# Routing weights transposed by VectorE instead of TensorE, stores on two queues, shared multiplies moved late

### What is the reference?

```python
x = x + _L0_ffn_ref(_L0_cond_ref(x, itok_B_1_198, L0_cond_weights), ...)
...
logits = x @ gate_w.T
topv, topi = jax.lax.top_k(logits, TOP_K)
rw = jax.nn.softmax(topv.astype(jnp.float32), axis=-1).astype(x.dtype)
W = jnp.zeros((N, E), x.dtype).at[jnp.arange(N)[:, None], topi].set(rw)
gu = jnp.einsum('nh,eih->nei', x, gu_w)
gate, up = (gu[..., :I], gu[..., I:])
inter = jax.nn.silu(gate) * up
inter_w = inter * W[:, :, None]
out = jnp.einsum('nei,ehi->nh', inter_w, dp_w)
sh_inter = jax.nn.silu(x @ sh_gate_w.T) * (x @ sh_up_w.T)
sh_out = sh_inter @ sh_down_w.T
sh_g = jax.nn.sigmoid(x @ sh_gate1_w.T)
out = out + sh_g * sh_out
```

### What does the change do?

`route` is padded with zeros from 65 to 96 columns (GpSimd, once). VectorE transposes it in blocks of 32x32, one instruction a half, right behind `router_normalise`. That leaves expert 32g+e of tokens 128b+32q+t at partition 32q+e, so each half is stored by four DMAs, one for each q, two issued by SP and two by ScalarE; in DRAM, and so in the broadcast rows, a half's tokens stand in the order q, b, t, and GpSimd's multiplies read them back through a rearranged pattern. The TensorE transposes and ScalarE's copies are gone. SP loads pair 2's weights of half 0 ahead of the store of half 1. The shared expert's two multiplies on GpSimd move from iteration 0 to iteration 14.

```diff
@@ -41,7 +41,7 @@
     AX = mybir.AxisListType
 
 
-    routing_dram = nc.dram_tensor("routing_dram", (EXPERTS + 1, TOKENS), f32, kind="Internal").ap()
+    routing_dram = nc.dram_tensor("routing_dram", (96, TOKENS), f32, kind="Internal").ap()
 
 
     PIECES = [(0, 0, slice(0, HALF)), (0, 1, slice(0, HALF)), (1, 0, slice(HALF, TOKENS)),
@@ -95,9 +95,9 @@
         small = sb("small", [128, 2, 4 * TOP + 4])
         denom = sb("denom", [128, 2, 8])
         recip = sb("recip", [128, 2, 8])
-        route = sb("route", [128, BLOCKS, EXPERTS + 1])
+        route = sb("route", [128, BLOCKS, 96])
+        route_u = sb("route_u", [128, 2, 3, 128])
         logit_t = sb("logit_t", [LOGITS, HALF])
-        route_t = sb("route_t", [EXPERTS + 1, TOKENS])
         ident = sb("ident", [128, 128])
 
         gu_raw = sb("gu_raw", [128, 2, KC * 256])
@@ -152,9 +152,9 @@
         shifted_ready = sem("shifted_ready")
         exp_ready = sem("exp_ready")
         route_ready = sem("route_ready")
-        route_t_ps_ready = sem("route_t_ps_ready")
-        route_t_ready = sem("route_t_ready")
-        route_out = sem("route_out")
+        route_pad = sem("route_pad")
+        route_turned = sem("route_turned")
+        route_out = [sem(f"route_out{h}") for h in range(2)]
         gu_hi_ready = sem("gu_hi_ready")
         gu_ready = sem("gu_ready")
         dp_hi_ready = sem("dp_hi_ready")
@@ -195,6 +195,12 @@
             return copy(out, turned[rows, :, g, :].rearrange("c d g q -> c g q d"))
 
 
+        def turned_quarter(half, q):
+
+            at = slice(half * HALF + 128 * q, half * HALF + 128 * q + 128)
+            return (routing_dram[:, at].rearrange("(g e) x -> e g x", g=3),
+                    route_u[32 * q:32 * q + 32, half, :, :])
+
         @block.sync
         def _(sp):
             sp.dma_start(itok_sb[:, :], itok).then_inc(itok_in, 16)
@@ -237,9 +243,9 @@
             load_dp(2, 0)
 
             def store_route(half):
-                n = slice(half * HALF, (half + 1) * HALF)
-                sp.wait_ge(route_t_ready, half + 1)
-                sp.dma_start(routing_dram[:, n], route_t[:, n]).then_inc(route_out, 16)
+                sp.wait_ge(route_turned, half + 1)
+                for q in range(2):
+                    sp.dma_start(*turned_quarter(half, q)).then_inc(route_out[half], 16)
 
             def load_route(p, s, n, arrived):
 
@@ -250,11 +256,11 @@
 
             halves = [slice(0, HALF), slice(HALF, TOKENS)]
             store_route(0)
-            sp.wait_ge(route_out, 16)
+            sp.wait_ge(route_out[0], 64)
             load_route(0, 0, halves[0], route_first_in[0][0])
+            load_route(1, 1, halves[0], route_first_in[1][0])
             store_route(1)
-            load_route(1, 1, halves[0], route_first_in[1][0])
-            sp.wait_ge(route_out, 32)
+            sp.wait_ge(route_out[1], 64)
             load_route(0, 0, halves[1], route_first_in[0][1])
             load_route(1, 1, halves[1], route_first_in[1][1])
             sp.dma_start(sh_route_bc[:, :], routing_dram[EXPERTS:EXPERTS + 1, :].to_broadcast([INNER, TOKENS])
@@ -306,6 +312,7 @@
             pool.wait_ge(ident_step, 1)
             pool.affine_select(out=ident[:, :], in_=ident[:, :], compare_op=ALU.not_equal, fill=1.0,
                                base=0, pattern=[[-1, 128]], channel_multiplier=1).then_inc(ident_step, 1)
+            pool.memset(route[:, :, EXPERTS + 1:], 0.0).then_inc(route_pad, 1)
             pool.wait_ge(table_row_ready, 1)
             pool.indirect_dma_start(
                 out=gathered[:, :], out_offset=None, in_=cond_w,
@@ -321,21 +328,28 @@
                     pool.wait_ge(route_first_in[s][half], 32)
                 elif half == 0:
                     pool.wait_ge(route_in[s], i * 32)
-                pool.tensor_tensor(inter[:, j, :], inter[:, j, :],
-                                   route_bc[:, s, half * HALF:(half + 1) * HALF], ALU.mult
-                                   ).then_inc(weighted, 1)
+                value = inter[:, j, :].rearrange("p (b q t) -> p b q t", b=4, q=4)
+                pool.tensor_tensor(value, value,
+                                   route_bc[:, s, half * HALF:(half + 1) * HALF].rearrange(
+                                       "p (q b t) -> p b q t", b=4, q=4), ALU.mult).then_inc(weighted, 1)
 
             for j in range(SLOTS):
                 weight(0, j, True)
-            pool.wait_ge(sh_route_in, 16)
-            for half in range(2):
-                pool.wait_ge(sh_gated, half + 1)
-                pool.tensor_tensor(sh_inter[:, half, :], sh_inter[:, half, :],
-                                   sh_route_bc[:, half * HALF:(half + 1) * HALF], ALU.mult
-                                   ).then_inc(sh_weighted, 1)
-            with pool.Fori(1, PAIRS // 2) as i:
+            with pool.Fori(1, PAIRS // 2 - 2) as i:
                 for j in range(SLOTS):
                     weight(i, j, False)
+            pool.wait_ge(sh_route_in, 16)
+            for j in range(SLOTS):
+                weight(PAIRS // 2 - 2, j, False)
+                if j % 2 == 1:
+                    half = j // 2
+                    pool.wait_ge(sh_gated, half + 1)
+                    value = sh_inter[:, half, :].rearrange("p (b q t) -> p b q t", b=4, q=4)
+                    pool.tensor_tensor(value, value,
+                                       sh_route_bc[:, half * HALF:(half + 1) * HALF].rearrange(
+                                           "p (q b t) -> p b q t", b=4, q=4), ALU.mult).then_inc(sh_weighted, 1)
+            for j in range(SLOTS):
+                weight(PAIRS // 2 - 1, j, False)
 
 
         @block.scalar
@@ -391,10 +405,11 @@
                 act.wait_ge(logit_t_ps_ready, 1)
                 act.activation(logit_t[:, :], acc[0:LOGITS, 1, :], ACT.Copy).then_inc(logit_t_ready, 1)
 
-            def route_t_copy(half):
-                act.wait_ge(route_t_ps_ready, half + 1)
-                act.activation(route_t[:, half * HALF:(half + 1) * HALF], acc[0:EXPERTS + 1, half, :], ACT.Copy
-                               ).then_inc(route_t_ready, 1)
+            def store_route(half):
+
+                act.wait_ge(route_turned, half + 1)
+                for q in range(2, 4):
+                    act.dma_start(*turned_quarter(half, q)).then_inc(route_out[half], 16)
 
             def router_exp(half):
 
@@ -432,12 +447,12 @@
             router_exp(0)
             silu(0, 0, True)
             silu(0, 1, True)
-            route_t_copy(0)
+            store_route(0)
             split_gu(1, 0, False)
             silu(0, 2, True)
             router_exp(1)
             silu(0, 3, True)
-            route_t_copy(1)
+            store_route(1)
             shared_silu(0)
             shared_silu(1)
             shared_split_dp()
@@ -581,6 +596,14 @@
                                   recip[:, half, 0:4].rearrange("p (b e) -> p b e", e=1)
                                   .to_broadcast([128, 4, EXPERTS]), ALU.mult).then_inc(route_ready, 1)
 
+            def route_turn(half):
+
+                dve.wait_ge(route_pad, 1)
+                dve.wait_ge(route_ready, 2 * half + 2)
+                dve.transpose(route_u[:, half, :, :].rearrange("p g (b t) -> p b g t", b=4),
+                              route[:, 4 * half:4 * half + 4, :].rearrange("p b (g e) -> p b g e", g=3)
+                              ).then_inc(route_turned, 1)
+
             def shared_split_gu():
                 dve.wait_ge(sh_gu_hi_ready, 1)
                 dve.tensor_tensor(sh_gu_lo[:, :], sh_gu_raw[:, :], sh_gu_hi[:, :].bitcast(f32), ALU.subtract
@@ -612,11 +635,13 @@
             split_dp(0, 0)
             split_dp(0, 1)
             router_normalise(0)
+            route_turn(0)
             gate(0, 0, True)
             gate(0, 1, True)
             router_shift(1)
             gate(0, 2, True)
             router_normalise(1)
+            route_turn(1)
             split_gu(1, 0)
             gate(0, 3, True)
             shared_gate(0)
@@ -716,14 +741,6 @@
                     mm = pe.transpose(acc[:, 3, b * LOGITS:(b + 1) * LOGITS], logit_t[:, b * 128:b * 128 + 128],
                                       ident[0:LOGITS, 0:LOGITS])
                 mm.then_inc(logits_ready, 1)
-
-            def route_transpose(half):
-
-                pe.wait_ge(route_ready, 2 * half + 2)
-                for b in range(4):
-                    mm = pe.transpose(acc[0:EXPERTS + 1, half, b * 128:b * 128 + 128],
-                                      route[:, 4 * half + b, :], ident[:, :])
-                mm.then_inc(route_t_ps_ready, 1)
 
             def product(i, j, part, bank, done):
 
@@ -811,11 +828,9 @@
             logits_transpose()
             product(0, 0, 1, up_ps, up_done)
             gate_up(0, 1, True)
-            route_transpose(0)
             gate_up(0, 2, True)
             gate_up(0, 3, True)
             pe.wait_ge(sh_gu_ready, 1)
-            route_transpose(1)
```

### What did one profiled run look like?

How to read it: one execution, slowest core, us unless ns; L and a number is a source line. 1 busy time by engine, 2 the same in 40 slices (tenths; PEclk the granted TensorE clock), 3 DMA queues, 4 the chain that set the end, 5 groups by cost and what they waited for, 6 DMA issues and landing times.

```text
span 285.4 us, 4477 instructions
## 1 busy us (share of the span) xinstructions
PE 280.4 (98%) x1270; PEld 233.5 (82%) x1270; DVE 168.7 (59%) x263; ACT 112.3 (39%) x221; POOL 109.1 (38%) x75
## 2 busy tenths in 40 slices
PE   7999999999999999999999999999999999999995
PEld 7988888888888888888888888888888888888884
DVE  1698666666555456665545566655545666555673
ACT  2768542344443223444432234444322344443340
POOL 2001395443343344433433444334334443343340
DMA  4831696544333444433344444423444443332203
GB/s 116 279 94 57 166 263 181 130 129 121 90 101 93 110 129 129 129 114 98 79 113 111 129 129 129 120 89 87 108 110 129 129 128 98 112 96 62 74 0 147
DMA packets 17968, 33.55 MB, mean 118 GB/s; under 512 B 2762, under 2 KB 8394, under 8 KB 17964
## 3 DMA queue, kind: packets, MB, share of 16 engines
q1 hardware_dynamic: 17772, 33.24, 41.8%
q0 software_dynamic: 48, 0.13, 0.2%
q10 hardware_dynamic: 144, 0.13, 0.1%
HBM read 32.18 MB, written 1.31 MB: 117 GB/s over the span
## 4 chain that ended last, share of the span: by engine, by line
PE 98%; POOL 0%; issue 0%; DVE 0%; DVEq 0%; POOLq 0%
PE gate_ps L668 11%; PE gate_ps L667 11%; PE gate_ps L666 10%; PE acc L668 10%; PE acc L667 10%; PE acc L666 10%; PE up_ps L667 10%; PE up_ps L666 10%; PE up_ps L668 10%; PE gate_ps L801 2%; PE acc L680 1%; PE up_ps L691 1%; PE acc L700 0%; PE acc L772 0%; PE acc L771 0%; PE acc L724 0%
## 5 line engine op out<-in xcount | busy, mean ns | idle before, releaser
L324 POOL TENSOR_TENSOR inter<-inter,route_bc 128x512 f32<-128x512 f32 x64 | 104.2, 1631 | 162.9 <-DVE inter L527 134.4
L533 DVE TENSOR_TENSOR inter_lo<-inter,inter_hi 128x512 fp32r<-128x512 f32 x64 | 75.3, 1180 | 0.2
L366 ACT ACTIVATE dp_hi<-dp_raw 128x256 fp32r<-128x256 f32 x32 | 13.3, 417 | 150.4 <-PE acc L668 150.4
L518 DVE TENSOR_TENSOR dp_lo<-dp_raw,dp_hi 128x256 fp32r<-128x256 f32 x32 | 14.5, 457 | 91.3 <-ACT dp_hi L366 91.3
L666 PE MATMUL gate_ps<-h_hi,gu_hi 128*128 128x512 f32 x128 | 50.0, 390 | 0.0
L666 PE MATMUL up_ps<-h_hi,gu_hi 128*128 128x512 f32 x128 | 49.9, 390 | 0.0
L668 PE MATMUL gate_ps<-h_hi,gu_lo 128*128 128x512 f32 x128 | 49.9, 390 | 0.0
L667 PE MATMUL gate_ps<-h_lo,gu_hi 128*128 128x512 f32 x128 | 49.9, 390 | 0.0
L667 PE MATMUL up_ps<-h_lo,gu_hi 128*128 128x512 f32 x128 | 49.9, 390 | 0.0
L666 PE MATMUL acc<-inter_hi,dp_hi 128*128 128x512 f32 x128 | 49.9, 390 | 0.0
L667 PE MATMUL acc<-inter_lo,dp_hi 128*128 128x512 f32 x128 | 49.9, 390 | 0.0
(11 more groups left out here) (84 smaller groups left out, 201.1 us busy)
## 6 DMA issues: line engine op xcount, KB each, us to landing
route_bc<-routing_dram SPq DMA_DIRECT2D x60, 256.0 KB, 3.8
gu_raw<-in_gu_w SPq DMA_DIRECT2D x32, 256.0 KB, 3.9
dp_raw<-in_dp_w SPq DMA_DIRECT2D x32, 128.0 KB, 2.0
xt_sb<-in_x_t SPq DMA_DIRECT2D x2, 512.0 KB, 5.2
x_sb<-in_x SPq DMA_DIRECT2D x2, 512.0 KB, 4.0
route_bc<-routing_dram SPq DMA_DIRECT2D x8, 128.0 KB, 2.9
out_t<-out_sb SPq DMA_DIRECT2D x3, 256.0 KB, 2.0
routing_dram<-route_t SPq DMA_DIRECT2D x2, 130.0 KB
```

The lines of the kernel that those rows point to most:

```text
L324: pool.tensor_tensor(inter[:, j, :], inter[:, j, :], route_bc[:, s, half * HALF:(half + 1) * HALF], ALU.mult).then_inc(weighted, 1)
L366: act.activation(dp_hi[:, s, :], dp_raw[:, s, :], ACT.Copy).then_inc(dp_hi_ready, 1)
L518: dve.tensor_tensor(dp_lo[:, s, :], dp_raw[:, s, :], dp_hi[:, s, :].bitcast(f32), ALU.subtract).then_inc(dp_ready, 1)
L533: dve.tensor_tensor(inter_lo[:, j, :], inter[:, j, :], inter_hi[:, j, :].bitcast(f32), ALU.subtract).then_inc(inter_ready, 1)
```

### What were the times without the change?

| what | value |
|---|---|
| time, median of 3 (lowest, highest) | 286.92 us (286.77, 287.01) |
| profiled execution: its own time, its span | 286.89 us, 285.4 us |
| PE busy | 280.4 us, 98% |
| DVE busy | 168.7 us, 59% |
| ACT busy | 112.3 us, 39% |
| POOL busy | 109.1 us, 38% |
| waits of PE listed in the table of waits | 1.7 us, for the identity before the warm-up |
| granted clock, every stretch asked for | 1.00 |

### What was predicted before the run?

The prediction took TensorE, busy for 98% of the span, as the bound. Waits for gate(0, 0) and gate(0, 3) outweighed the removed transposes, a net +0.28: 286.92 + 0.28 = 287.20 us, range 286.40 to 287.80.

### Faster or slower?

The edit hardly moved the run time (+0.47%).

The changed kernel took 288.60 us (median of 16; 287.27 to 289.04) against 287.00 us for the kernel before beside it: ratio 1.0047, 95% interval [1.0038, 1.0056]. The profiled execution took 287.87 us with a span of 286.1 us; before it was 286.89 and 285.4 us. So the span grew by 0.7 us, and the time outside the span from 1.49 to 1.77 us.

The account below looks back on a forecast made before the run.

Parts of the forecast that it names:

- 0.87 us of TensorE's time is taken away: Eight transposes leave TensorE in two groups of four, 0.43 us for the first, the second the same: at most 0.87 us.
- the chain from silu(0, 2): From silu(0, 2) at 22.79 us through two table loads to gate(0, 3), ended 28.09; the second shared product waits for it.
- the transpose in front of gate(0, 0) turns -0.43 into +0.25 us: VectorE's transpose delays gate(0, 0) from 19.88 to 20.50 us, so TensorE's matmul at 21.43 comes at 21.68.
- the stores cost nothing: Off the start, stores, GpSimd multiplies and ScalarE splits cost nothing unless they hold TensorE back.
- The rival: Strongest case for slower: ScalarE's two store issues delay silu(0, 2) or shared silu by 0.6 us, 287.80; chance of slower 0.29.
- the second shared product moves from 28.50 to 28.78 us: Chain to gate(0, 3) moves by 0.25 us, second transpose and gu split ahead of it: 28.78 us, total +0.28.
- The term for the gu split ahead of gate(0, 3): On VectorE, the gu split and second transpose sit ahead of gate(0, 3), within the estimate of 28.78 us.
- 38% busy: GpSimd has idle time later, so late shared multiplies and an earlier second pair should change nothing.
- the rest costs nothing: Later TensorE works without gaps; late shared multiplies and an earlier second pair should change nothing.

### Why was the prediction wrong?

The forecast was 287.20 us, a loss of 0.28, range 286.40 to 287.80; the changed kernel took 288.60 against 287.00 us, at a ratio of 1.0047: a loss of 1.60 us by the medians, 1.35 by the ratio. In what follows, gate(0, j) is VectorE's multiply of slot j of iteration 0 (silu times up), silu(0, j) the ScalarE instruction before it, the gu split VectorE's low part of the next gate and up weights, and the second shared product the TensorE work that waits for gate(0, 3).

**The main cause.** The stores of the routing weights, split over SP's and ScalarE's queues, made most of the loss. With the same kernel and all eight stores issued by SP, the ratio to the kernel before was 1.0007 [0.9996, 1.0017], where the changed kernel had 1.0047 [1.0038, 1.0056] and in a repeat 1.0050 [1.0034, 1.0067]. So about 1.2 of 1.4 us went away with this edit alone. It ran on another chip than the repeat, each beside the kernel before; that the chips differ for this kernel isn't excluded. How the split stores cost the time is shown only in part:

- In some executions they land early enough that GpSimd's first multiply (26.77 to 28.06 us) runs into the gu split, which then took 1.34 instead of 0.65 us. That split stands ahead of gate(0, 3), on which TensorE waits. With GpSimd held back until gate(0, 3), the kernel took 287.76 us, and with gate(0, 3) ahead of the split 287.64, against 288.10 for the changed kernel beside them: 0.34 and 0.46 us less by the medians, 0.63 and 0.72 by the ratios.
- Those two kernels were still 0.7 to 0.95 us above the kernel before, and their profiles show only part of it: TensorE stood where it had before, or 0.23 us behind, and the time outside the span was 0.3 us longer. The rest is in executions longer than the profiled ones; the changed kernel's spans reached 287.2 us, and with all stores on SP seven of ten were 285.2 or 285.3. With GpSimd held back and only one half's stores on ScalarE, the medians were 0.27 and 0.34 us above the kernel before, on a third chip. How this rest arises is open.

Point by point:

- **That 0.87 us of TensorE's time is taken away.** Right as an upper bound. With VectorE's work reordered and all stores on SP, TensorE was 0.39 us ahead of the kernel before at the second shared product, and the kernel took 286.74 us, ratio 0.9984 [0.9974, 0.9994]. There TensorE had to wait for gate(0, 3), which ended at 27.85 us, at the end of the chain from silu(0, 2) that the forecast named.
- **That the transpose in front of gate(0, 0) turns -0.43 into +0.25 us.** Right in the mechanism: the transpose took 0.58 us, gate(0, 0) started at 20.55 (20.50 forecast), and the matmul behind came at 21.65 instead of 21.43 us, +0.22. That the number fits so well is in part luck. TensorE resumed at 21.34 us (21.45 forecast), and its next matmul came 0.31 us later, not 0.23; these two errors nearly cancel.
- **That the stores cost nothing, or at worst 0.6 us by delaying silu(0, 2), 287.80 us in all.** This step failed, and it is the main one. The sum has no term for the stores, and they made about 1.2 us. The rival named ScalarE's queue, but priced it too low and by one path only. In the profile after, silu(0, 2) wasn't delayed: ScalarE sat idle for 0.72 us ahead of it. The path is real where the transpose is late: with both transposes put behind the gates, ScalarE's two stores, waiting for the transpose, held silu(0, 2) back to 23.68 us, TensorE waited 1.32 us, and the kernel took 288.65 us.
- **That the second shared product moves from 28.50 to 28.78 us.** This failed in the profile after. The term for the gu split ahead of gate(0, 3) was sized at its time alone, 0.68 us, and it took 1.34; the product started at 29.25 us. In a repeat without the collision the split took 0.65 us, the product started at 28.66, and its second matmul came at 29.00 us instead of 28.73, +0.27: there the forecast of TensorE's path was right. The forecast counted GpSimd only as 38% busy. But the moment of its first multiply is set by the stores and loads of the routing weights, and the change moves exactly these. The Trainium skill, "SBUF — State Buffer", section "Who interferes with whom", says that a VectorE instruction with two inputs in SBUF contends with a GpSimd instruction that reads SBUF, and one with at most one such input doesn't (outside VectorE's two-port modes). The trace agrees: the split, with two, took 1.34 us and ended 0.55 us after the multiply, while gate(0, 3), with one input in PSUM, took 0.69 us right beside the same multiply in the kernel that puts it first.
- **That the rest costs nothing.** Half right. The late shared multiplies are free (0.9998 [0.9988, 1.0007] alone), GpSimd's 64 multiplies with rearranged reads took 1623 ns on average against 1631, and TensorE has no gap from 32 us on in the profile. But time less span, at nothing in the forecast, went from 1.49 to 1.77 us. All kernels with VectorE's transposes showed 1.75 to 1.88 us, all without 1.47 to 1.59. Neither ScalarE's stores nor the late multiplies make it, as runs without the one and with only the other showed; what does is open.
- **The range.** Its upper end, 287.80 us, allowed for one of these terms at a time. The collision (0.66 us between two executions of the same kernel) and the time outside the span (0.28 us) add up to more than the 0.6 us left above the forecast, and the open rest comes on top: the two alone would give 288.14 us.

### What carries over to other kernels?

When a change makes data arrive sooner, ask which engine starts sooner on it and what that engine then meets: here GpSimd's multiply, 0.9 us earlier, doubled a VectorE instruction on TensorE's path. A DMA issued by ScalarE stood in line with its computing: waiting for a late transpose, it held silu(0, 2) back to 23.68 us. So it belongs behind the work that others wait for, or on a queue that has nothing else to do; here the second choice took back about 1.2 us. Put an instruction that moves off the bottleneck engine behind the one that releases the bottleneck, and compare several executions, because a collision that hangs on the landing of a store is in one profile and not in the next, and the longest executions may be in no profile at all.

### What did the runs show of the hardware?

- VectorE's transpose of 128x384 float32 took 0.57 to 0.58 us, of 128x256 0.446 us, and one beside a GpSimd multiply (26.76 and 26.77 us) took no longer.
- The four stores of half 0, two on SP's and two on ScalarE's queue, were followed by their loads after 2.47 us in one execution and 4.33 us in another of the same kernel, from issue to issue.
- Two DMA issues on ScalarE's queue took 0.84 to 0.92 us, in which ScalarE did nothing else.
